# Two waits for TensorE added to GpSimd's gathers in the message stage of a graph-network kernel

### Which function is being tuned?

```python
row, col = edge_index[0], edge_index[1]
bond_weights = sigmoid(bond_emb @ Wa + ba)
messages = concatenate([h[row], h[col], bond_emb], axis=-1)
messages = relu(messages @ W1 + b1) @ W2 + b2
messages = messages * bond_weights
h_new = segment_sum(messages, row, num_segments=h.shape[0])
return h + h_new
```

### What does the change do?

GpSimd waits for two more semaphores in each oct's gathers. Ahead of the first quad it waits until TensorE has finished the products of the preceding oct (s_x); ahead of the second quad it waits until TensorE has finished the transposes of the same oct (s_t). Each added pair of instructions is one wait and one increment of a semaphore that nothing waits for.

```diff
             def gather(i, g):
                 pool.wait_ge(s_idx, i * OCTS + (g + 1))
                 pool.wait_ge(s_msg, i * (OCTS * HALF) + (MSG_0 - OCTS * HALF + HALF * (g + 1)))
+                pool.wait_ge(s_x, i * (2 * OCTS) + (X_0 + 2 * g))
                 pool.sem_inc(s_go, 1)
                 for k in range(HALF):
+                    if k == QUAD:
+                        pool.wait_ge(s_t, i * OCTS + (T_0 + g + 1))
+                        pool.sem_inc(s_go, 1)
                     pool.indirect_dma_start(
```

### What did one profiled run look like?

One profiled execution on the slowest core, in us unless ns is written; L12 is line 12 of the kernel. 1 busy time (PEld: TensorE's weight loads), 2 busy tenths in 40 slices (PEclk: granted clock), 3 DMA queues, 4 the chain that ended last, 5 costly groups with the idle time before them and its releaser, 6 DMA issues. The chain is left out here.

```text
span 18677.0 us, 273184 instructions
## 1 busy us (share of the span) xinstructions
PE 10276.2 (55%) x65727; PEld 9105.8 (49%) x65728; DVE 6802.6 (36%) x21937; ACT 3233.5 (17%) x8136; POOL 9626.5 (52%) x10125
## 2 busy tenths in 40 slices
PE   3333334445545545456666668666666656665665
PEld 2333334444444444445555555555555555555555
DVE  5333333333333333335555555333333333333334
ACT  0000001111111111100000003222222222222223
POOL 4666655555655555554444441344444444444443
PEclk8555557777777776767777778777777777777777
DMA  7411122222222222234444443222222222222224
GB/s 233 149 48 47 47 52 83 83 81 84 85 82 85 83 84 82 82 99 122 125 123 122 123 123 50 65 51 51 51 51 51 54 63 51 51 51 51 51 51 66
DMA packets 2218170, 1489.22 MB, mean 80 GB/s; under 512 B 1359045, under 2 KB 2013029, under 8 KB 2216290
## 3 DMA queue, kind: packets, MB, share of 16 engines
q0 software_dynamic: 377360, 782.89, 14.9%
q1 hardware_dynamic: 1796360, 583.64, 13.8%
q10 hardware_dynamic: 44230, 120.70, 1.8%
HBM read 1114.20 MB, written 483.77 MB: 86 GB/s over the span
## 5 line engine op out<-in xcount | busy, mean ns | idle before, releaser
L1736 POOL DMA_INDIRECT p<-q_rows,small x3432 | 3243.8, 945 | 3991.8 <-ACT p L1826 2466.4
L1774 PE MATMUL bank<-ring 128*128 128x256 f32 x3432 | 1559.6, 549 | 2232.8 <-ACT ring L1815 2211.5
L1131 POOL DMA_INDIRECT ring<-in_x,ring x1664 | 1572.6, 945 | 1612.3 <-PE bank L1161 1123.2
L999 POOL DMA_INDIRECT edges_a<-ring,small x1664 | 1599.5, 961 | 1173.0 <-issue 510.0
L999 POOL DMA_INDIRECT edges_b<-ring,small x1664 | 1599.2, 961 | 1128.3 <-issue 489.3
L894 DVE CUSTOM_DVE_ANT_0 ring<-bank,ring 128x99 f32<-128x99 f32 x3328 | 667.2, 257 | 3714.8 <-remote 3301.3
L752 POOL DMA_INDIRECT ring<-in_x,ring x1664 | 1572.7, 945 | 861.7 <-issue 487.1
L916 PE MATMUL bank<-ring,after 128*128 128x99 bf16 x3328 | 571.3, 262 | 2483.8 <-DVE small L894 2170.5
L1150 PE MATMUL bank<-p,ring 128*128 128x129 f32 x8320 | 1551.7, 340 | 694.4 <-issue 500.3
L1774 PEld LDWEIGHTS bank<-ring 128*128 128x128 f32 x3432 | 778.0, 280 | 2326.1 <-issue 2324.9
L1150 PEld LDWEIGHTS bank<-p,ring 128*128 128x128 f32 x8320 | 1394.8, 251 | 764.3 <-issue 762.8
(11 more groups left out here) (273 smaller groups left out, 17623.4 us busy)
## 6 DMA issues: line engine op xcount, KB each, us to landing
p<-edges_b SPq DMA_DIRECT2D x525, 262.0 KB
p<-edges_a SPq DMA_DIRECT2D x520, 262.0 KB
ring<-bonds_by_dst SPq DMA_DIRECT2D x3344, 32.0 KB
bonds_by_dst<-in_bond ACTq DMA_DIRECT2D x5, 20625.0 KB
ring<-edges_b SPq DMA_DIRECT2D x1920, 33.0 KB
ring<-edges_a SPq DMA_DIRECT2D x1792, 33.0 KB
p<-q_rows,small POOLq DMA_INDIRECT x3432
ring<-in_x,ring POOLq DMA_INDIRECT x3328
```

Of the source, the lines that this page charges most:

```text
L999: pool.indirect_dma_start(out=c.edges[s], out_offset=bass.IndirectOffsetOnAxis(ap=pos[:, k:k + 1], axis=0), in_=rec[:, k, :], in_offset=No ...
L1131: pool.indirect_dma_start(out=gath[:, at, 0:D], out_offset=None, in_=c.ins["x"], in_offset=bass.IndirectOffsetOnAxis(ap=ids[g][:, 0, k:k + ...
L1736: pool.indirect_dma_start(out=gath[g][:, k, :], out_offset=None, in_=c.q_dram, in_offset=bass.IndirectOffsetOnAxis(ap=gidx[g][:, k:k + 1], ...
L1774: nc.tensor.matmul(x_bank[q][:, r * 2 * D:(r + 1) * 2 * D], bond_t[n][:, pair, :], wide, start=True, stop=False, skip_group_check=True)
```

### How long did it take before?

| what | us |
|---|---|
| median of the timed runs | 18862.18 |
| the profiled execution's own time | 18678.68 |
| its span | 18677.0 |
| GpSimd's gathers of this stage, first to last start | 11856.7 to 18550.9 |
| GpSimd busy with them | 3243.8 |
| ScalarE's idle time before its first copy of an oct, L1814 | 4768.8 |
| late octs: start of ScalarE's first copy to start of TensorE's products | 2.1 |

### What was expected?

The prediction took a loop of burst, drain, copies, products and releasing messages, 15.6 us an oct, as the bound; 13.3 us an oct, 2.3 less times 428, about 980 us, gave 17880 us, range 17350 to 19000 us.

### What happened to the run time?

Faster: a run takes 6.7% less time than it did.

| what | before | after |
|---|---|---|
| timed runs, median, us | 18854.42 (18836.2 to 18879.01) | 17600.35 (17564.44 to 17608.65) |
| ratio after / before | | 0.9331, 95% interval 0.9319 to 0.9343 |
| the profiled execution's own time, us | 18678.68 | 17592.56 |
| its span, us | 18677.0 | 17590.6 |
| gathers, first to last start, us | 6694.2 | 5532.5 |

The account below looks back on a forecast made before the run.

Parts of the forecast that it names:

- signals are held late in a run of gathers and pass early in one: TensorE's signal is held until the burst has drained late in a burst; early, the products' signal passed 4.3 us after its start.
- one idle gap: Before the change, ScalarE's first copy started about 1.8 us after the last gather ended, though TensorE's transposes had ended earlier.
- fast branch: After the change the transposes' signal passes: copies at 1.5 us, products end at 9.7; 12.1 if their signal is held.
- messages that release the next burst: Before the change, the loop was burst, drain, copies, products, then messages that start the next gathers; 15.6 us an oct.
- TensorE slowed: Some slowing of TensorE expected after the change: 13.3 us an oct, 2.3 us less, about 980 us over 428 octs.
- a hedge between two branches: 13.3 us an oct, set between the case of 12.1 us and the case whose products end at 15.2 us.
- two octs of lead: After the change the gathers have less lead over their use, but two octs, enough for them to land.
- the tie to TensorE: The change ties the burst of gathers to TensorE, starting it when the preceding oct's products are signalled.
- the branch that ends at 15.2 us: Transposes' signal held for the first quad: GpSimd pauses, copies start at 7.1 us, products end at 15.2, little gained.
- only ScalarE held, GpSimd never pausing: Strongest way to be slower: copies start at 12.1 us, products end at 20.2, about 20830 us; slower had chance 0.23.

### Why the time fell, and where the prediction was right and wrong

**The cause.** In the kernel before, each oct was one series: eight gathers (9.7 us), 1.9 us until ScalarE saw the signal of transposes that were long done, its copies, the sigmoid, VectorE's one-hot matrices, the indices of the next gathers, and then those gathers. That is 15.6 us, of which GpSimd stood idle 5.8. With the waits added, the gathers of an oct run under the products of their own oct instead of those two octs earlier, their indices are a full oct old, and GpSimd waits only for the products' signal: 9.7 us of gathers and a pause of 2.6 to 2.9 us, 12.9 us an oct on average. The copies and all that follows them run under the next gathers. In the two traces GpSimd's idle time ahead of the gathers fell by 1152 us at equal busy time, and the stretch of gathers by 1162 us. The timed runs differ by 1254 us; the traced execution before took 18679 us beside a timed median of 18854. In the trace of a kernel as slow as that median, the one with the wait for the messages split in two (18861 us), the stretch is 6789 us, 1257 more than after the change. So nearly the whole gain lies in this stretch.

**What shows it.** Either wait alone brings nearly all of it: the first alone 6.99% (17409 us beside 18710), the midway one alone 5.61%, where both bring 6.69%. A wait for four of the oct's own gathers to land, with no tie to TensorE and the gathers still one to two octs ahead of their products, brings 7.34%. Common to all is a short pause after eight gathers on end (2.3 to 3.5 us in the median), in which ScalarE's copies come free while GpSimd still has gathers whose indices and buffers are ready, or gets them while the next four are issued. Moving the wait for the messages two octs later, without such a pause, brought 0.9%: the real lead fell from two octs to one, and the messages' end became the last link. Making the indices ahead of the one-hots, with no wait of GpSimd touched, brought 2.1% (395 us): a link of 1.2 us taken out of the series brought 0.9 us an oct.

**Right: signals are held late in a run of gathers and pass early in one.** The prediction read this from one idle gap. After the change ScalarE's copy starts 0.8 us after the first gather of a run (15008.63 against 15007.83), and the products' signal, made 4.6 us earlier, reached GpSimd only after the drain.

**Right: the order within an oct, and its fast branch.** The prediction had the run start at the preceding products' signal, the copies start near 1.5 us into it, and the next signal held to the drain, 12.1 us an oct. Measured are 0.8 us and 12.9 us. Two terms of the 12.1 were off in opposite directions: eight gathers had been counted at 10.3 us and take 9.7, and the drain with the signal took 2.9 us where 1.8 us had been counted.

**Wrong: what closes the series before.** The prediction let "messages that release the next burst" close it, as the trace names them. Releasing the gathers after half of the message activations changed nothing (ratio 0.9994, 0.9984 to 1.0004), and the gather starts before the last activation ends; the messages that its buffers wait for were done an oct earlier. It is the indices, 1.03 us from their start to the gather's.

**Wrong: TensorE slowed, 13.3 us an oct, 980 us in all.** The term was a hedge between two branches. The products got shorter instead, 3.7 us in the oct shown (15010.98 to 15014.66) where 6.0 had been counted. What slowed was TensorE's transposes: it stood idle 1007 us before them, where it had stood 48. Neither sets the oct shown: its products were done before its last gather was, and GpSimd went on only after the drain. The saving was 2.7 us an oct, not 2.3. That the 980 us came within 300 of the measured 1254 owes something to luck: the fast branch that did come would by its own 12.1 us have given about 1500.

**Wrong: two octs of lead.** The prediction let the gathers keep a lead of two octs, enough to land. They had two octs before, and with the waits they run in the same oct in which they are used. VectorE's additions of the gathered rows then wait for them to land: its idle time before these additions rose from 538 to 1343 us. ScalarE's messages waited for these additions 212 us in all (37 times), so the short lead cost little, but not nothing.

**Not needed: the tie to TensorE.** The prediction took the gain from tying the run of gathers to TensorE's products. A pause for the gathers' own landing, with no wait for TensorE, brought 7.34%, more than the two waits' 6.69%.

**Did not come: a pause midway.** In the branch that ends at 15.2 us GpSimd pauses midway for the held transposes. In the kernel with both waits the pause stands at the first wait (in 427 of the 428 octs behind the first, and in two midway). With the midway wait alone it does stand midway, and the oct is 13.3 us (5689.5 us from first to last gather, over 429), since the next four gathers follow with no gap; that kernel has no first wait, so the price of 15.2 us itself was not tested.

**Did not come: only ScalarE held, GpSimd never pausing, 20830 us.** GpSimd's own waits are held as well.

**Open.** What holds the signals was not settled. It does not look like the bytes: with rows of 64 bytes instead of 512 the copy still started 1.9 us after the last gather's end, and the one run took 18747 us beside 18710. The Trainium skill's page "DMA: Bandwidth & Descriptors", section "Anatomy of one DMA — SWDGE (gpsimd) path", puts a DMA from GpSimd at about 2.0 us fixed plus bytes over 436 GB/s; by it 64 KB take an estimated 2.15 us and 8 KB 2.02 us. The runs agree that size hardly counts: GpSimd's wait for the landing of its own gathers ended 2.3 us (median) after the last one issued, and the 1.9 us did not move with the bytes. Why signals of other engines should wait for that landing no run here shows. How much of the gain a shorter lead brings by itself is open too, since the one run that shortened it alone also made a link of the series about 1.1 us longer.

### What carries over to other kernels?

Where an engine issues a long run of indirect DMAs and the next run hangs on a chain that begins when this one has drained, look for what in that chain can be made ready a turn earlier, and let the run restart at the first link instead of the last. A wait added to the engine that sets the time can shorten it, if the wait ends sooner than the chain it replaces. A releaser named by a trace is a guess from times: a release that is moved and changes nothing tells more.

### What did the runs show of the hardware that was not expected?

Late in a run of gathers not only signals but single instructions got stuck: after the change TensorE's matmul lane stood idle 1007 us before its bf16 transposes (702 times), where it had stood 48 us before (2 times). VectorE's additions to the sums waited 452 us (429 times) for nothing that the profile shows, where it had been 63 us (42 times). In one oct after the change the last gather ended at 15004.92 and TensorE went on at 15006.72, 1.8 us later; GpSimd followed at 15007.83.

```profile
L1765 PE MATMUL bank<-ident_b,ring x3440: 216/266/314, 11952.9 to 17484.5; 128*128 128x128 bf16 x192
its engine sat idle before it (us, times) until:
  issue: 1006.6, 702
```

A wait of GpSimd for the products' signal cost 2.6 to 2.9 us although the products were done before the last gather of the run had been issued.
